# The linear map of each pair moved half a body ahead, and the order of the sums into h2 turned round

## What was changed

The halves of the linear map are done in plain order, 12 in steps 0 to 8 of the pair's own body and the first four in steps 13 to 15 of the body before; the first body does all 16 of its own and four of the next. ScalarE copies `lin` to h2's place at step 9 (12 in the first body), and VectorE adds both sign parts with two operations in place of one. The maximum of a pair moves to the next body's step 5. In the last body h2's transposes stand behind step 12 and both halves of the last sign product run in the loop. Weights are loaded earlier, the last mask pair is loaded in two parts, and the masks are shared out anew between VectorE and ScalarE.

```diff
-HALVES = ((0, 0), (1, 0), (0, 1), (1, 1), (2, 0), (2, 1), (3, 0), (3, 1),
-          (4, 0), (4, 1), (5, 0), (6, 0), (7, 0), (5, 1), (6, 1), (7, 1))
-DVE_STEPS = (1, 3, 4, 12, 13, 15)
-DVE_FIRST = (1, 3, 5, 13, 15)
+HALVES = tuple((k, i) for k in range(KC) for i in range(2))
+FIRST_LINEAR = (0, 1, 1, 1, 2, 1, 2, 2, 1, 2, 2, 1, 0, 0, 0, 0)
+OWN_LINEAR = (1, 2, 1, 2, 1, 2, 1, 1, 1, 0, 0, 0, 0, 0, 0, 0)
+AHEAD_LINEAR = (0, 0, 0, 0, 0, 0, 0, 0, 0, 0, 0, 0, 0, 1, 1, 2)
+DVE_STEPS = (1, 3, 4, 6, 12, 13)
+DVE_FIRST = (1, 3, 5, 8, 12, 13)
...
 def linear_halves(p, s):
-    if p == LAST - 1 and s >= 5:
-        return [(p, h) for h in ((0, 1), (2,), (3, 4), (5,), (6, 7), (8,), (9, 10), (11,), (12, 13), (14,), (15,))[s - 5]]
-    if s >= 5:
-        return [(p, s - 5)]
-    if s < 4 and p > 0:
-        return [(p - 1, h) for h in ((11,), (12,), (13,), (14, 15))[s]]
-    return []
+    own = FIRST_LINEAR if p == 0 else OWN_LINEAR
+    first = sum(own[:s]) + (sum(AHEAD_LINEAR) if p > 0 else 0)
+    halves = [(p, first + j) for j in range(own[s])]
+    if p < LAST:
+        halves += [(p + 1, sum(AHEAD_LINEAR[:s]) + j) for j in range(AHEAD_LINEAR[s])]
+    return halves
...
# TensorE
+            def transpose_last_h2():
+                pe.wait_ge(s_sb, B - 1)
+                pe.wait_ge(ht_sb, 2 * LAST)
+                for half in range(2):
+                    for c in range(4):
+                        mm = pe.transpose(quarters(half)[:, c, :], h2t[:, LAST, 4 * half + c, :], eye[:])
+                    mm.then_inc(ht_mm, 1)
...
             def linear(p, h):
                 k, i = HALVES[h]
-                if k == 0:
-                    wait(pe, h2_sb, 2 * p - 1 + i)
+                if h == 0:
+                    wait(pe, lin_sb, p)
                 if h % 8 == 0:
                     pe.wait_ge(xw_sb, 2 * p + h // 8 + 1)
+                    pe.wait_ge(xt_lo_sb, 2 * p + h // 8 + 1)
...
# ScalarE
-            def scaled_other_part(b):
+            def evac_linear(p):
+                act.wait_ge(lin_mm, p + 1)
...
+                nc.scalar.activation(h2_of(p).rearrange("p (n c) -> p n c", n=2), lin[:], ACT.Copy).then_inc(lin_sb, 1)
...
+                    if s == (12 if p == 0 else 9):
+                        evac_linear(p)
                     if s == 12 and n < PAIRS:
-                        xt_high(n)
+                        for half in range(2):
+                            xt_high(n, half)
+                            side_by_side(n, half)
...
# VectorE
-            def both_parts(b):
-                dve.wait_ge(dif_sb, b + 1)
-                r = rows_of(b % 2)
+            def add_difference(b):
+                dve.wait_ge(lin_sb, b // 2 + 1)
+                dve.wait_ge(sign_used, KC * b + KC)
+                r, other_rows = rows_of(b % 2), rows_of(1 - b % 2)
                 part = h2_of(b // 2)[r, :].rearrange("p (n c) -> p n c", n=2)
                 nc.vector.scalar_tensor_tensor(out=part, in0=dif[b % 2][r], scalar=const[r, b:b + 1], in1=part,
+                                               op0=ALU.mult, op1=ALU.add).then_inc(own_sb, 1)
+                dve.wait_ge(own_sb, b + 1)
+                nc.vector.scalar_tensor_tensor(out=part, in0=dif[b % 2][other_rows], scalar=const[r, b:b + 1], in1=part,
                                                op0=ALU.mult, op1=ALU.add).then_inc(s_sb, 1)
-            def add_linear(o, i):
...
-                    if s == 10:
-                        both_parts(2 * p)
-                    if s == 11 and o >= 0:
+                    if s == 10 and p > 0:
+                        add_difference(2 * p)
+                    if s == 11 and p == LAST:
                         abs_max(o)
                     if s == 12 and n < PAIRS:
                         xt_low(n)
+                    if s == 12 and p == LAST:
+                        for half in range(2):
+                            evac_h2(LAST, half, half)
+                        dve.wait_ge(ht_sb, 2 * LAST + 2)
+                        abs_max_of(h2t[:, LAST, :, 0:C], LAST)
```

More of the change, by code:

```diff
@@ L53 @@
 KEEP = 0.8
-HALVES = ((0, 0), (1, 0), (0, 1), (1, 1), (2, 0), (2, 1), (3, 0), (3, 1),
-          (4, 0), (4, 1), (5, 0), (6, 0), (7, 0), (5, 1), (6, 1), (7, 1))
-LOW_DONE = HALVES.index((7, 0))
-DVE_STEPS = (1, 3, 4, 12, 13, 15)
-DVE_FIRST = (1, 3, 5, 13, 15)
+HALVES = tuple((k, i) for k in range(KC) for i in range(2))
[4 more added lines that the diff above has]
+DVE_FIRST = (1, 3, 5, 8, 12, 13)
 SIGNS_AHEAD = 4
@@ L91, in by_dve @@
 def by_dve(t):
+    if t >= CHUNKS - 2:
+        return t == CHUNKS - 1
+    if t == 1:
+        return True
     return (t - LEAD) % STEPS in (DVE_STEPS if t >= STEPS + LEAD else DVE_FIRST)
@@ L103, in linear_halves @@
 def linear_halves(p, s):
-    if p == LAST - 1 and s >= 5:
-        return [(p, h) for h in ((0, 1), (2,), (3, 4), (5,), (6, 7), (8,), (9, 10), (11,), (12, 13), (14,), (15,))[s - 5]]
-    if s >= 5:
-        return [(p, s - 5)]
-    if s < 4 and p > 0:
-        return [(p - 1, h) for h in ((11,), (12,), (13,), (14, 15))[s]]
-    return []
-LAST_HALVES = {1: (0,), 2: (1,), 3: (2, 3), 4: (4,), 5: (5, 6), 6: (7,), 7: (8, 9), 8: (10,), 9: (11, 12), 10: (13,),
-               11: (14, 15)}
+    own = FIRST_LINEAR if p == 0 else OWN_LINEAR
[4 more added lines that the diff above has]
+    return halves
 LAST_PARTS = (slice(0, HALF), slice(HALF, HALF + QT), slice(HALF + QT, L))
@@ L262, in adaln_attn_ffn @@
         odd_stored = sem("odd_stored")
-        bias_late_in = sem("bias_late_in")
+        bias_late_in, last_mask_in = sem("bias_late_in"), sem("last_mask_in")
         late_stored = [sem(f"late_stored{i}") for i in range(len(LATE_STORED))]
@@ L271, in adaln_attn_ffn @@
             sem, ["row_mm", "y_mm", "dt_mm", "f_mm", "corr_mm", "flag_mm", "xt_mm", "ht_mm"])
[L272 to L277, removed]
+        sign_used, lin_mm, last_t, mm_done, last_mm = map(sem, ["sign_used", "lin_mm", "last_t", "mm_done", "last_mm"])
+        y_sb, dt_sb, sq_sb, exp_sb, xt_hi_sb, xw_sb, act_sign, lin_sb, w_hi_act = map(
+            sem, ["y_sb", "dt_sb", "sq_sb", "exp_sb", "xt_hi_sb", "xw_sb", "act_sign", "lin_sb", "w_hi_act"])
         last_dif_act, wq_act, first_rnd, rnd_sb, acc_sb, last_acc = map(
@@ L286, in adaln_attn_ffn @@
                   "xb_sb", "general"])
[L287 to L290, removed]
+        xt_lo_sb, dve_sign, own_sb, s_sb, ht_sb, amax_sb, w_lo_sb = map(
+            sem, ["xt_lo_sb", "dve_sign", "own_sb", "s_sb", "ht_sb", "amax_sb", "w_lo_sb"])
+        rows_sb, last_dif_dve, wq_dve, amax_row_sb, sc_sb, scales = map(
+            sem, ["rows_sb", "last_dif_dve", "wq_dve", "amax_row_sb", "sc_sb", "scales"])
         own_rnd, first_low, first_q, low_sb, q_sb, scaled_sb, res_sb, last_scaled, last_res = map(
             sem, ["own_rnd", "first_low", "first_q", "low_sb", "q_sb", "scaled_sb", "res_sb", "last_scaled", "last_res"])
-        pool_const, ones_sb, w_hi_pool, zero_rows, amax_all_sb = map(
-            sem, ["pool_const", "ones_sb", "w_hi_pool", "zero_rows", "amax_all_sb"])
+        pool_const, ones_sb, w_hi_pool, amax_all_sb = map(
+            sem, ["pool_const", "ones_sb", "w_hi_pool", "amax_all_sb"])
         def high_done(k):
@@ L308, in load_mask @@
                 i = 2 * u % R
+                if u == CHUNKS // 2 - 1:
+                    sp.dma_start(ring_i[:, i, :], mask_units[u][:, 0, :]).then_inc(mask_in[u % (R // 2)], 16)
+                    sp.dma_start(ring_i[:, i + 1, :], mask_units[u][:, 1, :]).then_inc(last_mask_in, 16)
+                    return
                 sp.dma_start(ring_i[:, i:i + 2, :], mask_units[u]).then_inc(mask_in[u % (R // 2)], 16)
@@ L329, in _ @@
             load_mask(1)
+            load_w(2)
             load_mask(2)
-            load_w(2)
+            load_w(3)
             load_mask(3)
-            load_w(3)
+            load_w(4)
             load_mask(4)
+            load_w(5)
+            load_w(6)
             for p in range(PAIRS):
@@ L341, in _ @@
                         load_mask(t // 2)
-                    if p == 0 and s in (1, 3, 5, 7):
-                        load_w(4 + s // 2)
+                    if p == 0 and s == 1:
+                        load_w(7)
                     if s == 2 and m < PAIRS:
@@ L355, in _ @@
                         sp.dma_start(bias_late[:], consts[:, 0:L].broadcast_to([P, L])).then_inc(bias_late_in, 16)
-            sp.wait_ge(last_lin, 2)
+            sp.wait_ge(lin_mm, PAIRS)
             sp.wait_ge(odd_stored, 16 * len(ODD_STORED))
@@ L426, in transpose_h2 @@
             def transpose_h2(o, half, bank):
-                pe.wait_ge(h2_sb, 2 * o + 2)
+                pe.wait_ge(s_sb, 2 * o + 2)
                 for c in range(4):
@@ L448, in difference @@
                 lhs = xs[p % 2][:, c, 2 * par:2 * par + 2, :].rearrange("p a r -> p (a r)")
-                for i in range(1 if t >= CHUNKS - KC else 2):
+                for i in range(2):
```

(126 more changed lines are left out.)

## What the kernel has to compute

```python
# x: (32, 64, 1024) f32; mask: (32, 1024, 1024) int32; W of both maps: 1024 x 1024
y  = einsum('bct,bcd->bdt', x, cond_weights[itok])       # 64 x 64 map of each batch entry
x  = x + attn(y)          # softmax over the 6 largest autocorrelations (FFT), shifted copies added
h2 = einsum('bsi,oi->bso', x, W) + b                     # the linear map
h2 = h2 + einsum('bsi,bio->bso', x, 2 * mask - 1) * coeff[:, None, None]    # the sign part
q  = clip(round(h2 / (max|h2| / 127)), -127, 127)        # one scale over all of h2
x  = x + (q @ w_int.T).astype(bfloat16) * scale + bias
```

## Where the time went without the edit

| | |
|---|---|
| median time | 461.45 us |
| profiled execution, its own time | 461.75 us |
| its span | 460.0 us |
| TensorE matmuls busy | 444.9 us (97%) |
| VectorE busy | 314.0 us (68%) |
| ScalarE busy | 311.2 us (68%) |
| GpSimd busy | 4.1 us (1%) |
| DMA, mean | 362 GB/s |

### Profiler output for the unedited kernel

One profiled execution on the slowest core, in us unless ns is written; L12 is line 12 of the kernel. 1 busy time (PEld: TensorE's weight loads), 2 busy tenths in 40 slices (PEclk: granted clock), 3 DMA queues, 4 the chain that ended last, 5 costly groups with the idle time before them and its releaser, 6 DMA issues.

```text
span 460.0 us, 5946 instructions
## 1 busy us (share of the span) xinstructions
PE 444.9 (97%) x2080; PEld 317.9 (69%) x2080; DVE 314.0 (68%) x491; ACT 311.2 (68%) x387; POOL 4.1 (1%) x13
## 2 busy tenths in 40 slices
PE   7988899999999999999999999899999999999996
PEld 2465677777777777777777777678787887644443
DVE  1565875757575757575757685677665575789986
ACT  2788758586858585768576766677677667556652
POOL 0100000000000000000000000000000000000000
PEclk9899999999999999999999999999999999999999
DMA  7999999999999999999999999999999997923334
GB/s 286 416 416 418 414 419 379 414 371 417 371 426 396 421 368 421 369 420 375 426 407 420 401 421 372 419 378 410 390 422 380 337 388 299 360 94 143 160 155 184
DMA packets 30110, 166.54 MB, mean 362 GB/s; under 512 B 5619, under 2 KB 6003, under 8 KB 13684
## 3 DMA queue, kind: packets, MB, share of 16 engines
q1 hardware_dynamic: 26242, 153.09, 83.1%
q10 hardware_dynamic: 3826, 12.97, 7.4%
HBM read 153.46 MB, written 12.58 MB: 361 GB/s over the span
## 4 chain that ended last, share of the span: by engine, by line
PE 86%; DMA 7%; DVE 3%; issue 2%; ACT 1%; ACTq 1%; DVEq 0%
PE dif L450 24%; PE lin L474 11%; PE lin L475 11%; PE lin L476 11%; DMA ring_i<-in_mask 6%; PE ab L385 5%; PE dif L602 5%; PE ab L430 3%; PE lin L602 3%; PE ab L423 3%; PE ab L602 2%; PE dif L376 2%; PE ab L399 1%; PE ab L406 1%; PE dif L586 1%
## 5 line engine op out<-in xcount | busy, mean ns | idle before, releaser
L649 ACT ACTIVATE ring<-ring_i 128x1024 fp32r<-128x1024 int32 x161 | 162.9, 1051 | 42.5 <-DMA ring_i<-in_mask 41.9
L450 PE MATMUL dif<-ring,xs 128*128 128x512 f32 x504 | 170.7, 420 | 7.6 <-ACT ring L649 4.3
L450 PEld LDWEIGHTS dif<-ring,xs 128*128 128x128 f32 x504 | 87.6, 189 | 34.0 <-ACT ring L649 9.1
L475 PE MATMUL lin<-w_lo,xw 128*128 128x512 f32 x240 | 94.2, 393 | 0.0
L474 PE MATMUL lin<-w_hi,xw 128*128 128x512 f32 x240 | 94.2, 392 | 0.0
L476 PE MATMUL lin<-w_hi,xs 128*128 128x512 f32 x240 | 94.0, 392 | 0.0
L933 DVE TENSOR_SCALAR ring<-ring_i 128x1024 fp32r<-128x1024 int32 x95 | 63.9, 685 | 2.1 <-DMA ring_i<-in_mask 1.4
L476 PEld LDWEIGHTS lin<-w_hi,xs 128*128 128x128 f32 x240 | 45.1, 188 | 10.3
L475 PEld LDWEIGHTS lin<-w_lo,xw 128*128 128x128 f32 x240 | 45.0, 188 | 10.3
L474 PEld LDWEIGHTS lin<-w_hi,xw 128*128 128x128 f32 x240 | 45.1, 188 | 10.2
L940 DVE SCALAR_TENSOR_TENSOR h2t<-dif,const,h2t 64x1024 f32<-64x1024 f32 x31 | 39.7, 1280 | 6.2 <-ACT h2t L663 5.7
(11 more groups left out here) (154 smaller groups left out, 482.3 us busy)
## 6 DMA issues: line engine op xcount, KB each, us to landing
ring_i<-in_mask SPq DMA_DIRECT2D x128, 1024.0 KB, 8.8
w_raw<-in_w2t SPq DMA_DIRECT2D x8, 512.0 KB, 11.2
back<-x_scratch SPq DMA_DIRECT2D x8, 512.0 KB, 7.2
out<-back SPq DMA_DIRECT2D x8, 512.0 KB, 2.6
x_keep<-in_x ACTq DMA_DIRECT2D x7, 512.0 KB, 8.4
x_odd<-in_x ACTq DMA_DIRECT2D x7, 512.0 KB, 8.0
out<-x_keep SPq DMA_DIRECT2D x7, 512.0 KB, 2.6
x_scratch<-x_odd ACTq DMA_DIRECT2D x6, 512.0 KB, 7.7
```

The lines of the kernel that those rows point to most:

```text
L450: mm = pe.matmul(dif[par][:, i, :], lhs, ring[:, t % R, i * HALF:(i + 1) * HALF], start=(c == 0), stop=(c == KC - 1))
L475: pe.matmul(lin[:, i, :], xw[:, k, :], w_lo[:, k, cols], start=False, stop=False)
L649: nc.scalar.activation(ring[:, t % R, :], ring_i[:, t % R, :], ACT.Copy, scale=2.0, bias=-1.0)\
```

## Expected

The prediction took TensorE to bound the kernel from the second body on. It summed 461.5 + 47 of waits - 3.4 of gain to 505, then allowed for short old waits: 502 us, range 482 to 513.

## Timing with the edit

The kernel now needs 11.2% more time.

The changed kernel takes 512.98 us (median of five runs, 512.58 to 514.9) against 461.45 us before: a ratio of 1.1119 (95% interval 1.1092 to 1.1147), so 11% slower. The range of the prediction ended at 513, and the ratio times 461.45 gives 513.1: the time lies at or just above its edge, 11 us over the 502 us foretold.

The account below looks back on a forecast made before the run.

Parts of the forecast that it names:

- The wait: Step 13 of each body: TensorE stands some 3.4 us for the low parts of x1; 14 bodies give 47 us.
- costs nothing by itself: Sign part moved from ScalarE to VectorE: free by itself, as both engines are 68% busy.
- the gain: First body: nine halves move into its idle time, 6.2 us; five leave the next-to-last body, 3.4 us, four the last.
- short waits hidden in the old bodies: Bodies before the change: allowing for their short waits takes the forecast from 505 to 502 us.
- the earlier turn of the last h2: Last body: the earlier turn is eaten by VectorE's new queue ahead of the last mask; no size given.
- The strongest way to the other side: Step 13: low parts come early enough that TensorE never waits; only 6.2 us count, 455 us; faster by over 0.5%: 0.16.

## Review

### Why the direction was right and the size was short

**The wait was foreseen and came.** A half of a pair's linear map is three matmuls of 0.23 us, and the change moved the first four halves of each pair to the end of the body before, ahead of the pair's own body. The prediction said that TensorE, in each body, would stand at the first half ahead for some 3.4 us: VectorE makes the low parts of x1, which that half needs, 7.1 us after the check `count_clear`, and TensorE has only 3.7 us of matmuls until then. In the trace after, that half begins 7.37 us after the check, and a body takes 26.37 us in place of 23.31: 3.06 us more. This is the main cause: the 13 bodies between the checks of the second and of the fifteenth body are 39.8 of the 51.4 us by which the profiled span grew. Between the same marks TensorE's waits grew from 1.4 to 35.8 us. The stand came in three pieces and not at the half alone: 0.45 us for a mask that ScalarE converts behind its copy of `lin`, 0.66 us for the eviction of h2 that the transposes of x1 need, and 1.71 us at the half. The Trainium skill, in "PSUM — Partial Sum Buffer", section "Engine vs sequencer instructions", says that matmuls start and complete in program order and that VectorE's queue is strictly first in, first out. By that rule no later mask can pass the waiting half; the trace agrees: nothing of TensorE runs in the 1.71 us ahead of it.

**It is the lack of matmuls, and the place of the sign parts, more than the work moved to VectorE.** The two sign operations are 1.28 us each at any place. With them moved three steps later, behind the low parts, and nothing else changed, the kernel took 499.1 us in place of 512.98. With the halves spread one to a step as well, so that three of them (2.06 us) stand between the check and the first half ahead, and with `lin` copied out three steps later, it took 487.52 us. With no half ahead at all, and the sign parts where the change put them, it took 530.67 us: the wait for the low parts only moved one step on, to the 64 x 64 map of the pair after. Of the 3.06 us that each body grew by, the spread halves and the later sign parts take back 1.83, by order alone. In the 1.23 us that remain there is a wait for the low parts (0.58 a body) and one for a mask that VectorE converts behind the sign parts (0.49), so the prediction's step that the moved work "costs nothing by itself" holds only in the main. How much the new shares of the masks between VectorE and ScalarE cost was not run by itself.

**The step that failed is the gain.** The prediction let nine halves of 3 x 0.23 us move into the first body's idle time, 6.2 us that would cost nothing there; it took that body to be bound by mask loads. The first body did not take them for nothing: at the check of the second body, the end of what is called the first stretch here, the changed kernel is 10.2 us later. From 20 us to that check TensorE is busy for 42.07 us in place of 32.34 and idle for 6.66 in place of 6.20, so that none of the idle time was filled. Of the 9.7 us of additional busy time, 8.3 are the 12 additional halves ahead of this check, nine in the first body and three in the second, which are only done sooner there; the rest, 1.4, goes with a mean granted clock of 0.93 in place of 1.00. Before, masks that came late ended most of the idle time (5.4 us); after, mainly the low parts of the weights do (6.1 us in three waits), which the halves moved forward now reach before VectorE has made them. The longest of these waits, 3.33 us, goes back to a mask load all the same, by the chain of what ended last (start us, us, what):

```profile
21.62 13.06 DMA ring_i<-in_mask
...
34.70 0.69 DVE ring L893
35.40 1.15 DVE w_lo L924
...
36.68 0.47 PE lin L482
```

VectorE converts a mask ahead of the low parts of the weights, and waits 2.83 us for its load first. With the sign parts later, the halves spread and the first body's halves put later as well, the kernel took 487.1 us, 0.4 less than without the last of these. In its trace the clock is 1.00, nine halves more stand ahead of the check of the second body, and it comes 6.1 us later than before the change, just their 6.2 us. So the traces show that the first stretch grew by its additional matmuls, in either order, and kept its idle time. Why other waits took the place of those that the halves filled stays open; that the weights, loaded earlier, hold the masks back there is a rival that was not run.

**The sum in its parts.** The prediction gave the 13 bodies 13 x 3.4 = 44 us, the first stretch nothing, and the part behind the fifteenth check 3.4 of wait less 3.4 of gain. Measured were 39.8, 10.2 and 1.4. The prediction also took 3 us off for "short waits hidden in the old bodies", which were 1.4 us in all 13 bodies; that this brings its figure for the bodies nearer to the measured one is luck. So nearly all of the 11 us that the forecast was short are the first stretch.

**The last body went as said.** The prediction expected that the earlier turn of the last h2 would be eaten by VectorE's queue ahead of the last mask. From the fifteenth check to the end the changed kernel takes 99.9 us against 98.5, though ten halves (6.9 us) are already behind it. The chain of what ended last shows why (start us, us, what):

```profile
436.68 1.02 ACT h2t L632
437.70 1.90 ACT ring L619 x2
...
439.65 0.73 PE dif L464 x2
...
440.39 1.11 PE ab L444 x8
441.50 1.29 DVE h2t L910 x2
...
442.81 0.69 DVE amax_cols L919
443.50 0.61 DVE ring L893
...
444.16 0.74 PE dif L464 x2
```

First two masks stand behind the copy of `lin` on ScalarE, then the very last one behind the eviction and the maximum on VectorE. These stretches of the chain are 2.9 and 2.7 us; TensorE, with other matmuls to do in part of them, waits for 0.9 and 1.7 us.

**The strongest way to the other side did not happen.** It needed VectorE to have the low parts ready before TensorE reaches step 13; the wait there is 1.7 us in each of the 13 bodies, after 1.1 us of other waits in the steps before.

### What to carry to other kernels

When independent work (here the halves of a linear map) stands between the steps of a serial chain through other engines, its place is its worth: count what an in-order engine still has to do between the start of such a chain and the first instruction that needs its end, and compare it with the chain's length in the trace. Moving the filler elsewhere leaves the engine's total the same and lengthens every pass of the loop by the difference. And idle time at the start of a kernel is not to be counted as free for extra work before the trace shows that the inputs of that work are there by then; here the idle time stayed (6.66 us against 6.20).

### What was not expected of the hardware

In the first body of the changed kernel a stand of TensorE cost more than its own length. It stood 3.33 us until 36.68 us and 2.14 us until 41.63 us, and the granted clock of the stretches after (columns: stretch and its length, busy time and instructions of PE, PEld, DVE, ACT and POOL, granted clock, DMA share, GB/s) was:

```profile
32.00:38.00 6.00, 2.67 (x12) 1.64 (x11) 1.97 (x3) 3.17 (x3) 0.00 (x0) 1.00 1.02 405
38.00:42.00 4.00, 1.86 (x6) 1.08 (x5) 2.97 (x3) 2.29 (x4) 0.00 (x0) 0.55 1.02 422
42.00:46.00 4.00, 4.00 (x12) 3.10 (x12) 1.22 (x2) 0.00 (x0) 0.00 (x0) 0.59 0.51 209
46.00:50.00 4.00, 3.45 (x20) 2.71 (x19) 0.69 (x1) 2.63 (x4) 0.00 (x0) 1.00 0.55 193
```

Clocks of 0.55 and 0.59 are near the lower of the two levels, 1.2 GHz, and the chain shows the same matmul of 512 columns at 0.43 us in this stretch and at 0.23 us outside it:

```profile
42.39 0.43 PE lin L483
...
46.76 0.23 PE lin L483
```

The Trainium skill, "TensorE: Matmul & The Clock Gate", section "Wait — 56ns, not 53.3ns?", gives 426.7 ns from start to start for back-to-back matmuls of 512 columns on a cold array. The 0.43 us of this trace agree. A single stand of 2.74 us in the fifteenth body, until 415.92 us, was followed by the lower level too: the granted clock is 0.57 from 417 to 421 us. The shorter waits of the 13 bodies between the marks, of 0.45, 0.66 and 1.71 us in each, leave the clock at 1.00.
